# Quantising and turning the feed-forward weights later, and starting angles and first gathers earlier, in a kernel for an embedding, attention and quantised feed-forward

### Which function is being tuned?

```python
def tok(gene_ids, expr_values, ...):
    h = where(x < 0, special_emb[mapped], leaky(x[..., None] * W1 + b1))
    emb = gene_emb[gene_ids] + leaky(h) @ W2 + b2 + pos_emb[None, :, :]
    return (emb - mu) * rsqrt(var + 1e-12) * gamma + beta

def attn(x, Wk, Wv, Wo, freqs):
    v = (x @ Wv.T).astype(complex64)
    rotors = exp(1j * (t[:, None] * freqs[None, :]))
    memory_trace = cumsum(v * rotors, axis=1)
    return real(memory_trace * conj(rotors)) @ Wo.T

def lpbq_dequant(w):                      # blocks of 32 inputs, 4 bits
    s = maximum(max(abs(wb), axis=-1) / 7, 1e-12)
    return clip(round(wb / s), -8, 7) * s

def ffn(x, w_gate, w_up, w_down):         # act_qdq: 16 bits, one scale for the whole tensor
    x = act_qdq(x)
    up, gate = act_qdq(x @ lpbq_dequant(w_up).T), act_qdq(x @ lpbq_dequant(w_gate).T)
    gate = act_qdq(gate * fixed_qdq_u16(sigmoid(gate)))
    return act_qdq(gate * up) @ lpbq_dequant(w_down).T

h = tok(x, expr)                          # 16 x 1024 tokens, H = 256, inner size 768
h = h + attn(layernorm(h))
h = h + ffn(layernorm(h))
```

### What does the change do?

`prepare`: GpSimd adds b2 to the second half of the positions and subtracts its parts, which VectorE did before; ScalarE makes the angles and rounds their turns there, the latter before in `attend`; the ids and rows of chunks 0 and 1 are loaded there and their genes gathered. `attend`: angles stay in aside 0, the block maxima go from aside 1 to aside 2, quantising the gate matrix from aside 2 to aside 3; the up matrix is quantised, and both are halved and turned, in the last steps (34 to 36), the turned pieces in the bank of `ps_emb`. `gate_up`: the down matrix is quantised, halved and turned in asides 1 to 3. The weights' loads go from `prepare` to the start of `attend`. The work on each matrix is otherwise the same.

```diff
@@ -126,6 +126,8 @@
             go(j, k)
     for s in range(last * unroll, total):
         go(s // unroll, s % unroll)
+        if aside:
+            aside(s)
 
 
...
+
+def gather(pool, io, w, slot):
+
+    pool.wait_ge(w.rows_in[slot], 16)
+    for i in range(TPC):
+        pool.indirect_dma_start(w.gene[:, slot, i, :], None, io["gene_emb"],
+                                bass.IndirectOffsetOnAxis(ap=w.ids[:, slot, i:i + 1], axis=0))\
+            .then_inc(w.gathered[slot], 16)
+
+
+def quantise_step(dve, wnat, scale, inv, wq_done, base, k):
+
+    wait(dve, wq_done, base + k)
+    if k == 0:
+        ins = dve.tensor_tensor(wnat, wnat, inv.unsqueeze(2).to_broadcast([P, NB, BLOCK]), ALU.mult)
+    elif k == 1:
+        ins = dve.tensor_scalar(wnat, wnat, MAGIC, MAGIC, ALU.add, ALU.subtract)
+    elif k == 2:
+        ins = dve.tensor_scalar(wnat, wnat, 7.0, -8.0, ALU.min, ALU.max)
+    else:
+        ins = dve.tensor_tensor(wnat, wnat, scale.unsqueeze(2).to_broadcast([P, NB, BLOCK]), ALU.mult)
+    ins.then_inc(wq_done, 1)
 
...
@@ -219,9 +241,8 @@
                 if i < PARTS - 1:
                     link(dve.tensor_tensor(wrow[:, :], wrow[:, :], wpart[:, i, :], ALU.subtract))
             dve.wait_ge(place_in, 32)
-            for half in range(2):
-                link(dve.tensor_tensor(place[:, half, :, :], place[:, half, :, :],
-                                       b2[:, :].unsqueeze(1).to_broadcast([P, TPC, H]), ALU.add), f"place{half}")
+            link(dve.tensor_tensor(place[:, 0, :, :], place[:, 0, :, :],
+                                   b2[:, :].unsqueeze(1).to_broadcast([P, TPC, H]), ALU.add), "place")
             dve.wait_ge(spec_done, 2)
             link(dve.tensor_copy(grow[:, :], psG[0:NCOL, 0:H]))
             for i in range(PARTS):
@@ -230,10 +251,9 @@
                     link(dve.tensor_tensor(grow[:, :], grow[:, :], gpart[:, i, :], ALU.subtract))
             mark["parts"] = count[0]
             for j in range(PARTS - 1):
-                for half in range(2):
-                    apart(half, j)
-            dve.wait_ge(iota_ready, 1)
-            link(dve.tensor_copy(time[:, :], pos_int[:, :]), "time")
+                dve.wait_ge(cast_done, 2 * j + 1)
+                link(dve.tensor_tensor(place[:, 0, :, :], place[:, 0, :, :], w.pos[:, j, 0:TPC, :], ALU.subtract),
+                     f"rest{j}")
             for h in range(KH):
                 link(dve.scalar_tensor_tensor(out=w.wv[:, h, :], in0=psG[:, H:2 * H], scalar=-1.0 / H,
                                               in1=w.wv[:, h, :], op0=ALU.mult, op1=ALU.add))
...
@@ -266,6 +288,9 @@
                 sp.dma_start(w.erow[VROWS + NSPEC * j:VROWS + NSPEC * (j + 1), :], gpart[0:NSPEC, j, :])\
                   .then_inc(parts_out, 16)
             sp.wait_ge(rows_out, 16 * (2 * PARTS + 1))
+            sp.wait_ge(pad_zero, 1)
+            for i in range(2):
+                sp.dma_start(w.rows[0:VROWS + EROWS, i, :], dram.rows[:, i * CH:(i + 1) * CH]).then_inc(w.rows_in[i], 16)
             sp.wait_ge(parts_out, 16 * 3 * PARTS)
 
         @block.gpsimd
@@ -278,30 +303,53 @@
             for m in (w.ident, w.ident16, w.ident_b):
                 pool.affine_select(out=m[:, :], in_=m[:, :], compare_op=ALU.not_equal, fill=1.0, base=0,
                                    pattern=[[-1, P]], channel_multiplier=1).then_inc(ident_ready, 1)
+            pool.memset(w.rows[:, :, :], 0.0).then_inc(pad_zero, 1)
+            gather(pool, io, w, 0)
+            pool.wait_ge(place_in, 32)
+            pool.tensor_tensor(place[:, 1, :, :], place[:, 1, :, :], b2[:, :].unsqueeze(1).to_broadcast([P, TPC, H]),
+                               ALU.add).then_inc(late_half, 1)
+            for j in range(PARTS - 1):
+                pool.wait_ge(late_half, j + 1)
+                pool.wait_ge(cast_done, 2 * j + 2)
+                pool.tensor_tensor(place[:, 1, :, :], place[:, 1, :, :], w.pos[:, j, TPC:2 * TPC, :], ALU.subtract)\
+                    .then_inc(late_half, 1)
+            gather(pool, io, w, 1)
 
         @block.scalar
         def _(act):
+            act.dma_start(freq[:, :], io["freqs"]).then_inc(freq_in, 16)
             act.dma_start(place[:, :, :, :].rearrange("p a i h -> p (a i) h"), io["pos"]).then_inc(place_in, 16)
             act.dma_start(b2[:, :], io["b2"]).then_inc(place_in, 16)
-            act.dma_start(freq[:, :], io["freqs"]).then_inc(freq_in, 16)
             for dst, src in ((w.gamma[:, :], io["gamma"]), (w.beta[:, :], io["beta"]), (w.wo[:, :, :], io["wo_t"])):
                 act.dma_start(dst, src).then_inc(norm_in, 16)
-            for m, name in enumerate(("w_gate", "w_up", "w_down")):
-                act.dma_start(w.wnat[m][:, :, :], io[name]).then_inc(w.wnat_in, 16)
-
-            for j in range(PARTS):
-                for half in range(2):
-                    act.wait_ge(dve_step, mark[f"place{half}" if j == 0 else f"rest{half}{j - 1}"])
-                    act.activation(w.pos[:, j, half * TPC:(half + 1) * TPC, :], place[:, half, :, :], ACT.Copy)\
-                       .then_inc(cast_done, 1)
+
+            act.wait_ge(freq_in, 16)
+            act.wait_ge(dve_step, mark["time"])
+            for h in range(KH):
+                act.activation(w.angle[:, h, :], time[:, :], ACT.Copy, scale=freq[:, h:h + 1]).then_inc(w.turns_ready, 1)
+            act.wait_ge(w.turns_ready, KH)
+            act.activation(w.turns[:, :, :], w.angle[:, :, :], ACT.Copy, scale=float(1 / TWO_PI), bias=MAGIC)\
+               .then_inc(w.turns_ready, 1)
+
+            def cast(j, half):
+                if half == 0:
+                    act.wait_ge(dve_step, mark["place" if j == 0 else f"rest{j - 1}"])
+                else:
+                    act.wait_ge(late_half, j + 1)
+                act.activation(w.pos[:, j, half * TPC:(half + 1) * TPC, :], place[:, half, :, :], ACT.Copy)\
+                   .then_inc(cast_done, 1)
+
+            cast(0, 0)
+            cast(0, 1)
+            act.wait_ge(w.turns_ready, KH + 1)
+            act.activation(w.turns[:, :, :], w.turns[:, :, :], ACT.Copy, bias=-MAGIC).then_inc(w.turns_ready, 1)
             act.wait_ge(dve_step, mark["parts"])
             for j in range(PARTS):
                 last = VROWS - PARTS + j + 1
                 act.dma_start(w.erow[j:last:PARTS, :], gpart[NSPEC:NCOL, j, :]).then_inc(parts_out, 16)
-            act.wait_ge(freq_in, 16)
-            act.wait_ge(dve_step, mark["time"])
-            for h in range(KH):
-                act.activation(w.angle[:, h, :], time[:, :], ACT.Copy, scale=freq[:, h:h + 1]).then_inc(w.turns_ready, 1)
+            for j in range(1, PARTS):
+                for half in range(2):
+                    cast(j, half)
 
...
@@ -343,24 +389,31 @@
         x2t = sb("x2t", [P, 2, KH, CH])
         scaled = sb("scaled", [P, TPC])
         chunk_max = sb("chunk_max", [P, NC])
-        wmax, wscale, winv = (sb(name, [P, 3, NB]) for name in ("wmax", "wscale", "winv"))
-        wtop, wall, wpow, wfac = (sb(name, [P, 3]) for name in ("wtop", "wall", "wpow", "wfac"))
+        wmax, wscale, winv = sb("wmax", [P, 3, NB]), sb("wscale", [P, 2, NB]), sb("winv", [P, 2, NB])
...
         @block.sync
         def _(sp):
-            sp.wait_ge(pad_zero, 1)
+            for m, name in enumerate(("w_gate", "w_up", "w_down")):
+                sp.dma_start(w.wnat[m], io[name]).then_inc(w.wnat_in, 16)
 
             def step(g, a, s, b, c, r, d, e):
-                if g:
+                if g and not (isinstance(g.c, int) and g.c < 2):
                     wait(sp, emb_done, g.c - 1)
                     wait(sp, gathered[g.s2], 16 * TPC * g.half)
                     sp.dma_start(ids[:, g.s2, :], io["ids"][g.c]).then_inc(rows_in[g.s2], 16)
...
             def step(g, a, s, b, c, r, d, e):
                 if r:
                     pool.wait_ge(scan_done, 4 * (r.c + 1))
@@ -424,7 +476,7 @@
                     pool.tensor_tensor(h0[:, b.s4, :, :], h0[:, b.s4, :, :],
...
                     pool.sem_inc(pool_turn, 1)
@@ -461,6 +513,8 @@
                 if d:
                     act.wait_ge(ln_ffn.total_done, TPC * (d.c + 1))
                     squared(ln_ffn, d, 0, h1[:, d.s2, :, :], ln_ffn.total, H, 1)
+                if d and is_chunk(d, NC - 3):
+                    first_half(1)
                 if s:
                     act.wait_ge(ln_emb.total_done, TPC * (s.c + 1))
                     wait(act, centred_done, TPC * s.c)
@@ -471,6 +525,8 @@
                     act.wait_ge(pre_done, a.c + 1)
                     wait(act, emb_done, a.c - 1)
                     act.activation(hid[:, a.s2, :], bank[0][:, :], ACT.Relu, scale=1.0 - SLOPE * SLOPE).then_inc(hid_done, 1)
+                if b and is_chunk(b, NC - 1):
+                    first_half(0)
                 if b:
                     act.wait_ge(h0_done, b.c + 1)
                     act.wait_ge(ln_attn.mean_done, b.c + 1)
...
@@ -478,6 +534,8 @@
                 if d:
```

(205 more changed lines are left out.)

21 lines of the change are left out of this document (15 added, 6 removed).

### What did one profiled run look like?

The page is one execution under the profiler, slowest core; times in us unless marked ns, Lnnn a source line. Parts: engine busy times, 40 slices in busy tenths (PEclk is TensorE's granted clock), DMA queues, the critical chain, the costliest instruction groups (busy, mean ns, idle before and its releaser), DMA issues. The chain is left out here.

```text
span 1722.6 us, 26418 instructions
## 1 busy us (share of the span) xinstructions
PE 1500.2 (87%) x8182; PEld 898.7 (52%) x8182; DVE 1377.2 (80%) x2121; ACT 1031.7 (60%) x1922; POOL 516.9 (30%) x332
## 2 busy tenths in 40 slices
PE   2579999999998599999999999987778873999998
PEld 1356666666666344444444444433333332888887
DVE  7789999999998477777777777699999997444543
ACT  4659999999998422222222222499999994333332
POOL 3367888888886100000000000022322321000000
PEclk9679999999999799999999999999999996999999
DMA  4103233233332223333333333488888843478886
GB/s 143 36 27 113 101 107 105 106 109 109 112 111 79 105 111 133 146 140 128 125 143 146 123 133 122 160 299 300 302 301 299 277 156 125 131 251 310 311 316 242
DMA packets 100441, 283.87 MB, mean 165 GB/s; under 512 B 18207, under 2 KB 36134, under 8 KB 100262
## 3 DMA queue, kind: packets, MB, share of 16 engines
q1 hardware_dynamic: 76030, 245.62, 39.6%
q10 hardware_dynamic: 18216, 20.85, 3.4%
q0 software_dynamic: 6144, 16.79, 3.3%
HBM read 143.90 MB, written 139.30 MB: 164 GB/s over the span
## 5 line engine op out<-in xcount | busy, mean ns | idle before, releaser
L862 PE MATMUL unit_ps<-x_parts,ffn 128*128 (+1 forms) x1152 | 438.4, 381 | 67.7 <-ACT hd_gate L1130 63.7
L863 PE MATMUL unit_ps<-x_parts,ffn 128*128 (+1 forms) x1152 | 437.4, 380 | 0.0
L864 PE MATMUL unit_ps<-x_parts,ffn 128*128 (+1 forms) x1152 | 437.4, 380 | 0.0
L1161 POOL TENSOR_SCALAR hd_sigq<-hd_sig 128x1024 uint16<-128x1024 f32 x96 | 100.5, 1047 | 764.2 <-ACT hd_sig L1134 544.1
L934 ACT ACTIVATE gu_up<-unit_ps 128x1024 f32<-128x1024 f32 x96 | 98.3, 1024 | 371.4 <-PE unit_ps L864 371.4
L862 PEld LDWEIGHTS unit_ps<-x_parts,ffn 128*128 128x128 f16 x1152 | 112.7, 98 | 238.8 <-ACT hd_gate L1130 81.4
L1300 PE MATMUL dn_ps<-ffn,dn_hi 128*128 128x256 f16 x768 | 210.3, 274 | 14.1 <-DVE dn_lo L1315 14.1
L1301 PE MATMUL dn_ps<-ffn,dn_hi 128*128 128x256 f16 x768 | 210.1, 274 | 0.0
L1302 PE MATMUL dn_ps<-ffn,dn_lo 128*128 128x256 f16 x768 | 210.1, 274 | 0.0
L1278 ACT ACTIVATE dn_int<-x_parts,factor 128x3072 int16<-128x3072 f32 x32 | 91.3, 2855 | 179.5 <-DMA x_parts<-prod_scratch 72.4
L864 PEld LDWEIGHTS unit_ps<-x_parts,ffn 128*128 128x128 f16 x1152 | 112.9, 98 | 134.1 <-issue 1.1
(11 more groups left out here) (175 smaller groups left out, 2901.3 us busy)
## 6 DMA issues: line engine op xcount, KB each, us to landing
up_scratch<-gu_up SPq DMA_DIRECT2D x96, 512.0 KB, 2.6
prod_scratch<-hd_prod SPq DMA_DIRECT2D x72, 512.0 KB, 3.5
x_parts<-prod_scratch SPq DMA_DIRECT2D x24, 1536.0 KB, 8.8
bridge<-up_scratch SPq DMA_DIRECT2D x64, 512.0 KB, 4.4
h_scratch<-h SPq DMA_DIRECT2D x32, 512.0 KB, 2.6
x2t_scratch<-x2t SPq DMA_DIRECT2D x32, 512.0 KB, 2.6
bridge<-x2t_scratch SPq DMA_DIRECT2D x32, 512.0 KB, 3.9
hd_up_last<-up_scratch SPq DMA_DIRECT2D x32, 512.0 KB, 4.5
```

What stands on the lines that cost most here:

```text
L862: pe.matmul(ps[:, i * CH:(i + 1) * CH], wa, hi, start=(h == 0), stop=False)
L863: pe.matmul(ps[:, i * CH:(i + 1) * CH], wa, lo, start=False, stop=False)
L864: mm = pe.matmul(ps[:, i * CH:(i + 1) * CH], wb, hi, start=False, stop=(h == KH - 1))
```

### How long did it take before?

| | before |
|---|---|
| median of 3 (lowest to highest) | 1723.67 us (1721.87 to 1724.88) |
| profiled execution: time, span | 1724.38 us, 1722.6 us |
| busy over the span: TensorE, VectorE, ScalarE, GpSimd | 1500.2, 1377.2, 1031.7, 516.9 us |
| 0 to 20 us: TensorE, VectorE, ScalarE, GpSimd busy | 3.03, 15.71, 6.57, 2.40 us |
| 40 to 60 us | 7.62, 17.37, 9.25, 8.81 us |
| 80 to 100 us | 13.13, 18.27, 9.74, 13.40 us |
| 160 to 180 us (all stages of attention at work) | 19.11, 19.41, 19.32, 17.19 us |
| 580 to 620 us (end of attention, start of gate and up) | 28.13, 20.40, 12.91, 0.00 us |
| 640 to 660 us (gate and up) | 20.00, 15.04, 5.72, 0.00 us |

### What was predicted before the run?

The prediction took VectorE to pace attention's fill and TensorE to be full in gate and up. Its terms, 24 us saved less 8 in the drain and 2.5 in gate and up, gave about 13 us less: 1710.5 us, range 1703 to 1718.

### Did it help?

The edit saved 0.71% of the run time.

The change took 1712.04 us (median of 4 runs, 1707.69 to 1713.69), against 1723.23 us before (4 runs, 1721.87 to 1724.88): a ratio of 0.9929, 95% interval 0.9916 to 0.9941, or 11.2 us less. Run once more beside the experiments it took 1710.27 us (4 runs, 1707.82 to 1711.46) against 1723.35 us (13 runs): 0.9923, interval 0.9905 to 0.9940. The profiled execution of the change took 1707.69 us, the fastest of its four, with a span of 1705.9 us; the repeat was profiled at a span of 1709.7 us. The repeat's profiled execution took 1711.46 us, close to the first median.

A forecast was written before the change was run, and what follows sets the result against it.

The forecast's parts named there:

- 8 lost in the drain: Drain of attention's pipeline: 8 us lost, from two insertions (6 to 7 us) and turning and copies (3 us, about 2 returning).
- Fill, 24 us saved: Fill of attention's pipeline: VectorE sets the pace; two weight-preparing stretches between its chunk steps, 24.2 us, vanish.
- The first block, 3 to 5 us longer and as much saved behind it: First block: GpSimd's added work and gathers put the barrier 3 to 5 us later; already rounded turns save about that.
- Two insertions in the drain, 6 to 7 us: Before the last two chunks' rotations: operations inserted in VectorE's waits, slowed beside GpSimd's additions, delay 6 to 7 us.
- Turning in the last steps, 3 us, with 2 us returned by the clock: Attention's last steps: turning and copies cost some 3 us; about 2 may return, TensorE being busy before the last product.
- Gate and up, 2.5 us: First steps of gate and up: TensorE is full, so 24 of 72 transposes (7.0 us) cost about 2.5 us.

### Why was the prediction right, and what in it was off?

Forecast were 1710.5 us (1703 to 1718), from 1723.7: 24 us saved in the fill, 8 lost in the drain, 2.5 in gate and up. Measured were 1712.04 us, and 1710.27 us in a second set. The gain was 11.2 and 13.1 us for a forecast of about 13. The two traces of the change give 16.7 us (1707.69 us, the fastest of its set) and 12.9 us (1711.46 us, near the first median).

**The main cause.** The kernel became faster because two stretches of weight preparation, 24.2 us of VectorE's time between the steps of attention's fill, left it while VectorE was what the next step waited for. With the weights' part of the change alone (the block maxima moved with it, the first block left as it was) the kernel took 1708.86 us against 1723.35 us, 14.5 us less; with the new first block alone it took 1728.43 us, 5.1 us more. The start of VectorE's work in the fifth step of the fill went from 106.60 us to 83.94 us (84.75 us in the repeat). Of the 24.2 us, 6.3 were VectorE's turns with GpSimd (three operations took 3.91, 3.90 and 2.98 us, and 1.82, 1.75 and 0.96 us elsewhere) and 1.7 a wait for ScalarE.

**Fill, 24 us saved: held, at its upper end.** By step 7 the traces show 24.4 and 21.7 us. That the first meets the forecast so closely is partly luck: the 3.1 us of the later start are in it, and against them the first quantising, which became 2.0 us shorter (5.5 in place of 7.5 us), and about 1 us from elsewhere. Most of the difference between the traces goes with TensorE's clock: 1.00 from 80 to 90 us in one, 0.66 in the other, where VectorE waited 5.12 in place of 2.84 us. The prediction read the fill as VectorE's alone. With the weights gone, VectorE waits longer for TensorE there (8.3 us in the fill of the change and 10.6 us in its repeat, 5.2 before), so its clock now decides over some 2 us.

**The first block, 3 to 5 us longer and as much saved behind it: the step that was off.** VectorE began the angles at 32.15 us in place of 29.05. In the kernel before, the block opened at about 25.15 us and VectorE waited some 4 us more; now it opens at about 32 us and VectorE starts at once. So the block was 7 us longer, 4 us were saved behind it, and the account was 3.1 us negative, not even. GpSimd had to wait for ScalarE's casts before it could subtract (3.26 us at 22.67 us) and gathered after that until about 30 us. The new first block alone, the weights left in the fill, made the kernel 5.1 us slower, and there the angles began 6.0 us late. In the change the loss did not reach the end. The traces suggest why: the block maxima stand behind the first sums now, and with the old first block the genes held up the first sums to 43.23 us, against 42.60 us with the new one. Neither was tried by itself. The forecast had put this step at nothing, and it came out near nothing in the change for reasons that the forecast did not name.

**Two insertions in the drain, 6 to 7 us: held.** Measured 6.2 us in both traces. The cause given was that VectorE's operations take twice as long beside GpSimd's additions. It is borne out: with those three additions cut to one column, the operations fell from 3.89, 2.99 and 3.90 us to 1.75, 0.96 and 1.75 us, and the two steps from 35.28 to 29.04 us, which is what they took before (29.06). What the three operations took beyond that adds up to 6.3 us. The 3.91 us that the forecast took its price from was read a little wrong: VectorE stood there beside GpSimd's product with the sines (88.52 to 91.91 us) and ended 1.6 us after it, and the additions came later. The effect is the same. It is not slowness but turn-taking, both engines stand still in turn: GpSimd's addition of beta took 3.87 us in place of 2.36.

**Turning in the last steps, 3 us, with 2 us returned by the clock: mis-sized.** Net cost was 0.2 us in one trace and 1.5 us in the other, about the 1 us that the two numbers make, but neither number was right. The cost was 1.2 us in both: the turning fell into TensorE's idle time ahead of the last output product, and what remained was ScalarE's copying of the last turned pieces, for which VectorE waited 1.39 in place of 0.17 us. The return was a matter of chance: the output product took 5.16 and 6.50 us in the two traces of the change, against 6.20 us before, and 3.72 us in the kernel with the weights' part alone, whose last steps are the same. So between 2.5 us came back and 0.3 us was lost.

**Gate and up, 2.5 us: somewhat too high.** Up to the next block the gain shrank by 1.9 and 0.9 us. Twelve transposes took 0.83 us there, at the full clock, so that 24 take about 1.7 us. The price of 7.0 us for 72 came from the fill, where the granted clock of 10 us stretches lay between 0.50 and 1.00. The Trainium skill, TensorE: Matmul & The Clock Gate, section "What's actually happening", gives TensorE two states, 1.2 and 2.4 GHz; the rows agree, as in the kernel before the 16 matmuls of an output product took 3.62 us from 560 to 570 us, at a granted clock of 1.00 (2.4 GHz), and 6.20 us from 576.14 us on, with 0.50 (1.2 GHz) up to 579 us and a mean of 0.59 over the whole product.

### What carries over to other kernels?

Preparation that stands between the first steps of a pipeline costs about its full length when it is on the engine that paces the fill (24.2 us here, of which 21 to 24 us came back). Moved to where that engine waits, it costs what exceeds the wait. Before putting an operation into such a pause, look at what the neighbours do in it: VectorE's pauses of 3 to 4 us here were the time of GpSimd's additions, and taking turns, the two engines needed 6.2 us more. Measure the parts of a change alone: here one part gave the whole gain, and the other alone cost 5.1 us.

### What did the runs show of the hardware that was not expected?

- In these steps VectorE and GpSimd exclude each other for whole instructions, and it shows as a longer duration on both sides, not as a wait: 3.89 us for 1.75 and 3.87 us for 2.36 in one pair of neighbours. A profile reader finds no releaser there, and what the operations took beyond their usual time (6.3 us together) is close to the loss (6.2 us).
- GpSimd's issue of an indirect gather also takes longer in places where VectorE is at work. In the kernel with the weights' part alone, four gathers issued while VectorE worked on the angles took 3.03, 1.80, 2.58 and 2.72 us, those issued from 41.65 us on 0.94 to 0.95 us; in the new first block they take 0.94 to 1.17 us.
- Where TensorE pauses between pieces of work, the same program was granted different clocks in different executions (0.66 and 1.00 from 80 to 90 us), and the same 16 matmuls at the end of attention took 3.72, 5.16 and 6.50 us. The change's eight runs lie between 1707.69 and 1713.69 us.
